# A condition attention rebuilt on quarters of the array, ahead of six attention and feed-forward layers

## The chip, the cores and the metric

The kernel runs on one core of a Trainium2 chip. The metric is the device time of one execution in microseconds, here 4098.75 us in the median of 3 runs before the change (4095.58 to 4098.83).

## The reference

The input x and the side input have 32 sequences of 128 tokens with 128 channels. A condition stage makes the input of the layers: 16 heads of 8 channels, queries from the side input, keys and values from x, a length mask over the keys, and for each query one more key and value, its own:

```python
q = (seq2 + b_self) @ Wq + bq                        # [32, 16 heads, 128 queries, 8]
k, v = (concat(seq1 + b_prev, seq2 + b_self) @ Wk + bk), (concat(seq1, seq2) @ Wv + bv)
score = concat(where(key < seq_len, q @ k[:128].T * SCALE, -inf), (q * k[128:]).sum(-1) * SCALE)
w = softmax(score)                                   # 129 entries per query
attn = w[:, :-1] @ v[:128] + w[:, -1:] * v[128:]
cond = attn @ Wo + bo
for i in range(6):                                   # the layers
    cond = local_attention_layer(shift(cond)) + cond # 16 heads of 64, windows of 32
    cond = ffn_layer(shift(cond)) + cond             # layer norm, gated, 341 hidden channels
out = x + cond
```

All of it is float32. (The names are shortened, biases and shifts left where they matter.)

## The kernel before

The program is written by hand, engine by engine: each engine has its own instruction stream, and the streams meet only at semaphores (`wait_ge`). Each engine works its stream strictly in the order written, so an instruction that waits holds everything behind it on that engine. Three pieces follow each other: the condition stage over 32 elements, six layers, and the sum with x. The change touches the first and the few constants that it needs. What the condition stage writes, `resid`, is read by the layers; GpSimd's `split_first` waits for all 64 half writes (`c_out`).

In the condition stage a program-order pipeline is three elements deep: in one turn an engine works on the front of element a, the scores of b and the back of c (`c_iteration` on each engine). For one element:

- The two inputs (`xin`, one buffer, loaded by SP as soon as the last ones are transposed) are transposed by TensorE (lines 339, 340), copied to SBUF by VectorE (L856), and get their added vectors on GpSimd (L1148).
- Queries and keys are projected with channels on the partitions, values with keys on the partitions (`c_project`, `c_project_values`).
- GpSimd makes `km` (L1157): the 128 keys copied 16 times, each copy zero outside one head's 8 channels, 128x2048 elements. With it a matmul with 128 rows of contraction gives the scores of four heads at once, queries on the partitions, 4 x 128 keys along the row (`c_scores`). A bf16 matmul of one row adds the mask.
- VectorE takes the maximum over the keys of four heads at once (L878) and combines it with the self score (L882). ScalarE makes the exponentials head by head, with the negated maximum as the bias (L658).
- TensorE transposes the 16 probability matrices (L374), ScalarE copies four at a time to SBUF (L670), and 16 matmuls with the whole 128x128 matrix as weights and 9 columns (8 values and a one, for the denominator) follow (`c_av_`).
- VectorE divides (L893 to L900), TensorE transposes the result, VectorE adds the value bias (L904), TensorE projects, VectorE writes both halves of `resid` (L909).

A float32 matmul shows up as two matmul instructions in the trace, a transpose as one. Matmul helpers are at line 326, so tiles name them. In the layers, two kinds of matmul use halves of the array: the scores (`qT`, `kT`: 64 rows of contraction, two heads side by side) and the values (`v`, `probT`: 64 columns).

Of the kernel before, what the change touches and what calls it, by code (L numbers as in the profile page):

```python
# [30 lines left out]
Seq = namedtuple("Seq", "it pos par place")  # L31


def build(nc, t):
# [14 lines left out]
    with ExitStack() as ctx:  # L49
# [24 lines left out]
        iota4 = sb("iota4", [1, HG, 128])  # L74
        ones_row = sb("ones_row", [1, 128], BF16)
# [7 lines left out]
        km = region[:, 4096:6144].rearrange("p (h n) -> p h n", h=HC)  # L83
# [30 lines left out]
        xin = sb("xin", [128, 2, D])  # L114
        cw = sb("cw", [128, 4, D])
        cb = sb("cb", [128, 6])
        leni = sb("leni", [1, B], I32)
        lenf = sb("lenf", [1, B])
        mrow = sb("mrow", [1, HG, 128], BF16)

        spare = hid_raw[:, :, :].rearrange("p a b -> p (a b)")
        sT = spare[:, 0:256].rearrange("p (a b) -> p a b", a=2)
        sbT = spare[:, 256:512].rearrange("p (a b) -> p a b", a=2)
        cq = spare[:, 512:640]
        ck = spare[:, 640:896].rearrange("p (a b) -> p a b", a=2)
        qk_self = spare[:, 896:1024]
        cnum = spare[:, 1024:1152].rearrange("p (a b) -> p a b", a=HC)
        cnum2 = spare[:, 1152:1280].rearrange("p (a b) -> p a b", a=HC)
        att = spare[:, 1280:1408].rearrange("p (a b) -> p a b", a=HC)
        attT = spare[:, 1408:1536]  # L130
        cv = sb("cv", [128, HC, DC + 1])
        cvs = sb("cvs", [128, HC, DC])
        nself = sb("nself", [128, HC])
        cmax = sb("cmax", [128, HC])
        cnm = sb("cnm", [128, HC])
        dself = sb("dself", [128, HC])
        eself = sb("eself", [128, HC])
        cden = sb("cden", [128, HC])
        crd = sb("crd", [128, HC])


        bank = [ctx.enter_context(nc.psum_tensor(f"bank{i}", [128, 512], F32)) for i in range(8)]
# [11 lines left out]
        ld_xin = sem("ld_xin")  # L154
# [54 lines left out]
        c_tx = sem("c_tx")  # L209
        c_sT = sem("c_sT")  # L210
        c_sbT = sem("c_sbT")
        c_qk = sem("c_qk")
        c_vp = sem("c_vp")
        c_qke = sem("c_qke")
        c_ve = sem("c_ve")
        c_km = sem("c_km")
        c_prod = sem("c_prod")
        c_self = sem("c_self")
        c_nself = sem("c_nself")
        c_mrow = sem("c_mrow")  # L220
        c_sc = sem("c_sc")
        c_red = sem("c_red")
        c_max = sem("c_max")
        c_prob = sem("c_prob")
        c_ptp = sem("c_ptp")
        c_pt = sem("c_pt")
        c_av = sem("c_av")
        c_ds = sem("c_ds")
        c_es = sem("c_es")
        c_tail = sem("c_tail")  # L230
        c_att = sem("c_att")
        c_ta = sem("c_ta")
        c_attT = sem("c_attT")
        c_wo = sem("c_wo")
# [7 lines left out]
        c_red2 = sem("c_red2")  # L242
# [27 lines left out]

        def later(q, k=1):

            return q.pos is None or q.pos >= k

        @block.sync
        def _(sp):
# [3 lines left out]
            sp.dma_start(iota4[:, :, :], t["c_iota"]).then_inc(ld_const, 16)  # L280
            sp.dma_start(leni[:, :], t["seq_len"]).then_inc(ld_cond, 16)
# [5 lines left out]
            def load_xin(n):  # L287
                sp.dma_start(xin[:, 0:1, :], t["x"][bass.ds(n, 1), :, :].rearrange("b t d -> t b d")).then_inc(ld_xin, 16)
                sp.dma_start(xin[:, 1:2, :], t["fside"][bass.ds(n, 1), :, :].rearrange("b t d -> t b d")).then_inc(ld_xin, 16)
# [13 lines left out]
            load_xin(0)  # L303
            load_attn(0)
            load_ffn(0)
            with sp.Fori(1, B) as n:
                sp.wait_ge(c_tx, n)
                load_xin(n)
# [15 lines left out]
        def _(pe):  # L324
# [10 lines left out]
            def c_transpose(n, first):  # L335
                pe.wait_ge(ld_xin, n * 32 + 32)
                if not first:
                    pe.wait_ge(c_nself, n)
                nc.tensor.transpose(PJ[0][:, 0:128], xin[:, 0, :], ident[:, :])
                nc.tensor.transpose(PJ[0][:, 128:256], xin[:, 1, :], ident[:, :]).then_inc(c_tx, 1)  # L340

            def c_project(n, first):
                pe.wait_ge(c_sbT, n + 1)
                if not first:
                    pe.wait_ge(c_qke, n * 2)
                mm(PJ[1][:, 0:128], cw[:, 0, :], sbT[:, 1, :])
                mm(PJ[1][:, 128:384], cw[:, 1, :], sbT[:, :, :].rearrange("p a b -> p (a b)")).then_inc(c_qk, 1)

            def c_project_values(n, first):
                pe.wait_ge(c_sT, n + 1)  # L350
                if not first:
                    pe.wait_ge(c_ve, n * 2)
                mm(TR[0][:, 0:128], sT[:, 0, :], cw[:, 2, :])
                mm(TR[0][:, 128:256], sT[:, 1, :], cw[:, 2, :]).then_inc(c_vp, 1)

            def c_self_scores(n):
                pe.wait_ge(c_prod, n + 1)
                mm(PJ[0][:, 256:256 + HC], qk_self[:, :], hsel[:, :]).then_inc(c_self, 1)

            def c_scores(m, g, first):  # L360
                if g == 0:
                    pe.wait_ge(c_mrow, m + 1)
                    pe.wait_ge(c_km, m + 1)
                if g >= 2 or not first:
                    pe.wait_ge(c_prob, m * 4 + g - 1)
                mm(SC[g % 2][:, :], ones_row[:, :], mrow[:, :, :].rearrange("p a b -> p (a b)"), stop=True, group=False)
                mm(SC[g % 2][:, :], cq[:, :], km[:, 4 * g:4 * g + 4, :].rearrange("p a b -> p (a b)"), start=False, group=False).then_inc(c_sc, 1)

            def c_probT(m, g, first):
                pe.wait_ge(c_prob, m * 4 + g + 1)  # L370
                if g or not first:
                    pe.wait_ge(c_pt, m * 4 + g)
                for k in range(HG):
                    last = nc.tensor.transpose(PT[:, k * 128:(k + 1) * 128], prob[:, g % 2, k, :], ident[:, :])  # L374
                last.then_inc(c_ptp, 1)

            def c_av_(m, g, first):
                pe.wait_ge(c_pt, m * 4 + g + 1)
                if g == 0:
                    pe.wait_ge(c_ve, m * 2 + 2)  # L380
                    if not first:
                        pe.wait_ge(c_tail, m * 3)
                for k in range(HG):
                    h = HG * g + k
                    last = mm(OB[:, 9 * h:9 * h + 9], probT[:, g % 2, k, :], cv[:, h, :])
                last.then_inc(c_av, 1)

            def c_transpose_out(m, first):
                pe.wait_ge(c_att, m + 1)
                if not first:  # L390
                    pe.wait_ge(c_out, m * 2)
                nc.tensor.transpose(TR[1][:, 0:128], att[:, :, :].rearrange("p a b -> p (a b)"), ident[:, :]).then_inc(c_ta, 1)
# [959 lines left out]
```

## Time and profile before

| | |
|---|---|
| median of 3 runs | 4098.75 us |
| profiled execution | 4095.39 us, span 4093.6 us |
| busy, share of the span | PE 94%, VectorE 81%, ScalarE 79%, GpSimd 65% |
| condition stage | about 10.5 to 673.5 us of the span |
| mean granted TensorE clock | 0.937 of full speed |

The span runs from the first to the last instruction. Busy time is an average over very different pieces, so the rows further down are taken from the condition stage by itself, or from a layer where the text says so. "Idle before" is what an engine waited just before an instruction, and the arrow names what ended the wait. The granted clock has two levels, 0.50 (1.2 GHz) and 1.00 (2.4 GHz); a value between them is a mean over a stretch with both.

### The profile page before, as it was taken

To read this page: it belongs to the slowest core of one execution; us is meant where nothing else is said; L and a number is where in the kernel's file an instruction comes from. 1 tells how busy PE (TensorE), PEld (TensorE's weight loads), DVE (VectorE), ACT (ScalarE), POOL (GpSimd) and SP (SyncE) were. 2 spreads that over 40 slices of the span, in tenths; PEclk is the share of its full clock that TensorE was granted. 3 is DMA by queue.
4 is the path that set the end of the run, shared out by engine and by line. 5 is a ranking of instruction groups with operands and counts; after the bars stand their busy time and mean duration, and the time that the engine had idled before them with its cause. 6 is when DMAs were issued, how large, how long until landed. Compare 5 with 4: busy or idle time off the path is not lost.

```text
span 4093.6 us, 103057 instructions
## 1 busy us (share of the span) xinstructions
PE 3851.3 (94%) x29456; PEld 3056.3 (75%) x29456; DVE 3335.6 (81%) x11595; ACT 3222.0 (79%) x10877; POOL 2652.6 (65%) x2704
## 2 busy tenths in 40 slices
PE   7888888999988999989999899999899998999997
PEld 4555555888867888758888678888588886788885
DVE  4444446999978999889999789998799997899986
ACT  2333335999968999859999679999599997799994
POOL 2222225888856888748888568887388886588870
PEclk8777778999999999999999999999899999999998
DMA  1000000000000000000000000000000000000001
GB/s 41 7 6 6 6 6 1 1 0 0 0 22 7 0 0 0 0 28 1 0 0 0 22 7 1 0 0 0 28 1 0 0 0 22 7 1 0 0 0 42
DMA packets 29401, 27.10 MB, mean 7 GB/s; under 512 B 5297, under 2 KB 26671, under 8 KB 28464
## 3 DMA queue, kind: packets, MB, share of 16 engines
q1 hardware_dynamic: 29232, 25.08, 2.0%
q8 instruction: 78, 1.28, 0.1%
q14 instruction: 91, 0.75, 0.1%
HBM read 22.98 MB, written 2.10 MB: 6 GB/s over the span
## 4 chain that ended last, share of the span: by engine, by line
PE 83%; DVE 6%; issue 5%; ACT 4%; POOL 1%; DMA 0%; SPq 0%; DVEq 0%; ACTq 0%; POOLq 0%
PE bank L326 65%; PE bank L456 9%; PE bank L499 8%; ACT prob L721 1%; DVE cnm L882 1%; DVE hid_raw L1044 1%; DVE resid L1067 1%; PE bank L374 1%; ACT gate L788 1%; DVE xr L1057 1%; DVE resid L909 0%; DVE cmax L878 0%; POOL region L1200 0%; DVE xn L1062 0%; ACT hid L797 0%
## 5 line engine op out<-in xcount | busy, mean ns | idle before, releaser
L721 ACT ACTIVATE prob<-prob,nmax 128x128 f32<-128x128 f32 x3072 | 1194.7, 395 | 2.9 <-DVE nmax L973 2.9
L1194 POOL TENSOR_TENSOR region<-region 128x512 f32<-128x512 f32 x768 | 986.5, 1285 | 310.7 <-DVE region L950 215.4
L326 PE MATMUL bank<-wqkv,xs 128*128 128x512 f32 x3456 | 1104.1, 429 | 35.4 <-issue 14.9
L950 DVE TENSOR_TENSOR region<-bank,tab 128x1024 f32<-128x1024 f32 x768 | 915.9, 1212 | 29.7 <-ACT region L704 20.1
L1204 POOL TENSOR_TENSOR prob<-prob,rl 128x512 f32<-128x512 f32 x768 | 800.4, 1042 | 158.5 <-DVE rl L979 157.1
L973 DVE CUSTOM_DVE_ANT_0 prob<-bank,maskf,rnorm 128x128 f32<-128x128 f32 x3072 | 878.2, 345 | 14.1 <-issue 14.1
L326 PEld LDWEIGHTS bank<-wqkv,xs 128*128 128x128 f32 x3456 | 573.2, 192 | 177.8 <-issue 78.4
L1200 POOL TENSOR_TENSOR region<-region,rnorm 128x512 f32<-128x512 f32 x384 | 401.3, 1046 | 299.4 <-ACT rnorm L710 299.4
L721 ACT ACTIVATION_READ_ACCUMULATOR prob<-prob,nmax 128x1 f32 x3072 | 592.6, 193 | 0.0
L956 DVE TENSOR_REDUCE ss<-region 128x8 f32<-128x512 f32 x768 | 519.0, 677 | 0.0
L704 ACT ACTIVATE region<-bank 128x512 f32<-128x512 f32 x768 | 455.9, 594 | 78.6 <-PE bank L326 53.6
L456 PE MATMUL bank<-ident,region 128*128 128x128 f32 x3072 | 472.7, 277 | 9.1 <-POOL region L1200 8.8
L499 PE MATMUL bank<-ident,prob 128*128 128x128 f32 x3072 | 470.3, 276 | 5.5 <-ACT probT L729 4.0
L326 PE MATMUL bank<-kT,qT 64*128 64x128 f32 x6144 | 446.2, 285 | 10.0 <-DVE nmax L973 7.3
L729 ACT COPY probT<-bank 128x512 f32<-128x512 f32 x768 | 446.6, 582 | 8.6 <-PE bank L499 8.6
L456 PEld LDWEIGHTS bank<-ident,region 128*128 128x128 f32 x3072 | 362.7, 141 | 95.9 <-issue 32.1
L326 PEld LDWEIGHTS bank<-kT,qT 64*128 64x128 f32 x6144 | 373.4, 187 | 69.2 <-issue 48.2
L326 PE MATMUL bank<-probT,v 128*64 128x128 f32 x6144 | 420.2, 279 | 4.8 <-issue 4.3
L326 PEld LDWEIGHTS bank<-probT,v 128*64 128x64 f32 x6144 | 327.8, 136 | 104.2 <-issue 104.2
L499 PEld LDWEIGHTS bank<-ident,prob 128*128 128x128 f32 x3072 | 354.7, 141 | 60.2 <-issue 10.2
L326 PEld LDWEIGHTS bank<-oT,wo 128*128 128x128 f32 x3072 | 372.3, 192 | 18.8 <-issue 3.0
L326 PE MATMUL bank<-oT,wo 128*128 128x128 f32 x3072 | 374.8, 275 | 1.7 <-DVE oT L985 1.7
(100 smaller groups left out, 5506.6 us busy)
## 6 DMA issues: line engine op xcount, KB each, us to landing
region<-in_Wqkv SPq DMA_DIRECT2D x6, 1536.0 KB, 6.3
wo<-in_Wo SPq DMA_DIRECT2D x6, 512.0 KB, 7.0
xin<-in_x SPq DMA_DIRECT2D x32, 64.0 KB, 1.7
xin<-in_fside SPq DMA_DIRECT2D x32, 64.0 KB, 1.9
out<-region SPq DMA_DIRECT2D x8, 256.0 KB, 2.3
w_raw<-in_W SPq DMA_DIRECT2D x6, 341.0 KB
w_raw<-in_W SPq DMA_DIRECT2D x6, 128.0 KB
w_raw<-in_W SPq DMA_DIRECT2D x6, 42.5 KB
```

What stands on the lines that cost most here:

```text
L326: return nc.tensor.matmul(out, lhsT, rhs, start=start, stop=stop, skip_group_check=not group)
L456: last = nc.tensor.transpose(to[:, k * 128:(k + 1) * 128], uv[:, c, 0, k * 128:(k + 1) * 128], ident[:, :])
L499: last = nc.tensor.transpose(PT[:, k * 128:(k + 1) * 128], prob[:, g, k, :], ident[:, :])
L704: nc.scalar.activation(sq[:, c, :], PJ[(2, 0, 3, 1).index(c) % 2][:, :], ACT.Square).then_inc(sq_done[c], 1)
L721: last = nc.scalar.activation(prob[:, g, k, :], prob[:, g, k, :], ACT.Exp, bias=nmax[:, g, k:k + 1], scale=-1.0, accum_out=lsum[:, g, k:k ...
L729: nc.scalar.copy(probT[:, g, :, :].rearrange("p a b -> p (a b)"), PT[:, :]).then_inc(probT_done[g], 1)
L950: nc.vector.tensor_tensor(uv[:, c, :, :].rearrange("p a (h d) -> p a h d", h=8), x, tb, ALU.mult).then_inc(rot_done[c], 1)
L956: nc.vector.tensor_reduce(ss[:, 8 * c:8 * c + 8], sq[:, c, :].rearrange("p (h d) -> p h d", h=8), AX.X, ALU.add).then_inc(ss_done[c], 1)
L973: last = nc.vector.tensor_tensor_reduce(prob[:, g, k, :], SC[g % 2][:, k * 128:(k + 1) * 128], maskf[:, :], rnorm[:, h:h + 1], -3.0 * NEG, ...
L1194: nc.gpsimd.tensor_tensor(u, u, w[:, :, ::-1, :], ALU.add).then_inc(add_done[c], 1)
L1200: nc.gpsimd.tensor_tensor(u, u, rnorm[:, 16 + 8 * i:24 + 8 * i].unsqueeze(2).to_broadcast([128, 8, DH]), ALU.mult).then_inc(knorm_done[i], 1)
L1204: nc.gpsimd.tensor_tensor(prob[:, g, :, :], prob[:, g, :, :], rl[:, g, :].unsqueeze(2).to_broadcast([128, HG, 128]), ALU.mult).then_inc(pr ...
```

## The change

The condition stage is written anew on all engines; the layers and the end are not touched. Per element:

- **Biases are folded.** b_prev and b_self go through the weights once, at the start (three matmuls, three VectorE operations), so inputs are copied once, by ScalarE, and get nothing added. The value bias goes through Wo into the output bias.
- **First scores, on quarters of the rows.** `km` holds the keys four times, not 16: copy j keeps of every 32 channels the 8 of head j in that quarter. Quarter r of the rows (channels 32r to 32r+31) then gives the scores of heads 4r to 4r+3 with 32 rows of contraction, in bank r. They serve the maxima alone, four VectorE reductions of 128x512.
- **Second scores, keys by queries.** The maxima, combined with the self scores, are transposed once (`c_turn_max`). For each j and quarter r one matmul computes the scores again, keys on the partitions and queries along the row, and a second one subtracts the maximum of each query (`sel` and `nmT`). ScalarE takes exponentials of 128x512 from the bank at once, with the length mask as the bias per partition. No probability is transposed.
- **Values, on quarters of the columns.** With keys on the partitions, the exponentials are the moving operand and 32 padded value columns the weights; each r writes its own 32 partitions, and four j add up. A second set of 16 matmuls with ones gives the denominators, already spread over the channels. The result has channels on the partitions, so the output projection follows without a transpose.
- **Self terms** are computed channel by channel as well (`same_head` spreads a self score over its 8 channels).
- GpSimd has no work in the stage; `split_attention(0)`, its twelve weight operations before the first layer, then stands first in its stream. `xin` has two buffers.

```diff
+        km = xr[:, :, :].rearrange("p a (j n) -> p a j n", j=4)
+        pT = probT
+        c_av = bank[4][:, 0:128]
+        c_l = bank[4][:, 128:256]
...
+            def c_scores(q):
+                pe.wait_ge(cq_done, q.n + 1)
+                pe.wait_ge(km_done, q.n + 1)
+                pe.wait_ge(prod_done, q.n + 1)
+                pe.wait_ge(cv_done, q.n + 1)
+                pe.wait_ge(mrow_done, q.n + 1)
+                if later(q):
+                    pe.wait_ge(es_done, q.n)
+                    pe.wait_ge(vself_done, q.n)
+                if later(q, 2):
+                    pe.wait_ge(c_out, q.n * 2 - 2)
+                for r in range(4):
+                    mm(bank[r][:, :], ones_row[32 * r:32 * r + 1, :], mrow[32 * r:32 * r + 1, q.par, :].unsqueeze(1).to_broadcast([1, 4, 128]), group=False)
+                for r in range(4):
+                    last = mm(bank[r][:, :], cq[rows(r), q.par, :], km[rows(r), q.par, :, :].rearrange("p j n -> p (j n)"), start=False, group=False)
+                last.then_inc(cs_done, 1)
...
+            def c_shifted(q):
+                pe.wait_ge(nmT_done, q.n + 1)
+                if later(q):
+                    pe.wait_ge(osum_done, q.n)
+                    pe.wait_ge(den_done, q.n)
+                for j in range(4):
+                    n = slice(128 * j, 128 * j + 128)
+                    for r in range(4):
+                        mm(bank[4 + r][:, n], km[rows(r), q.par, j, :], cq[rows(r), q.par, :], True, False, group=False)
+                    for r in range(4):
+                        last = mm(bank[4 + r][:, n], sel[rows(r), j, :], nmT[rows(r), q.par, :], False, True, group=False)
+                last.then_inc(shifted, 1)
...
+            def c_times_v(q):
+                for r in range(4):
+                    pe.wait_ge(pT_done[r], q.n + 1)
+                pe.wait_ge(cv_done, q.n + 1)
+                for j in range(4):
+                    for r in range(4):
+                        mm(c_av[rows(r), :], v_pad[:, q.par, r, 32 * j:32 * j + 32], pT[:, r, j, :], j == 0, j == 3, group=False)
+                for j in range(4):
+                    for r in range(4):
+                        last = mm(c_l[rows(r), :], ones_pad[:, 32 * j:32 * j + 32], pT[:, r, j, :], j == 0, j == 3, group=False)
+                last.then_inc(cav_done, 1)
...
+            def c_output(q):
+                pe.wait_ge(att_done, q.n + 1)
+                if q.pos is None or q.pos + 1 < B:
+                    pe.wait_ge(cmax_done[1], q.n + 2)
+                if q.pos is None or q.pos + 2 < B:
+                    pe.wait_ge(cv_done, q.n + 3)
+                mm(c_o, cw[:, 3, :], attT).then_inc(co_done, 1)
...
+            def c_exp(q, r):
+                act.wait_ge(shifted, q.n + 1)
+                act.wait_ge(lenb_done, q.n + 1)
+                if later(q):
+                    act.wait_ge(cav_done, q.n)
+                nc.scalar.activation(pT[:, r, :, :].rearrange("p j n -> p (j n)"), bank[4 + r][:, :], ACT.Exp,
+                                     bias=lenb[:, q.par:q.par + 1]).then_inc(pT_done[r], 1)
...
+            def c_keys(q):
+                dve.wait_ge(qk_psum, q.n + 1)
+                dve.wait_ge(cq_done, q.n + 1)
+                if later(q, 2):
+                    dve.wait_ge(shifted, q.n - 1)
+                nc.vector.scalar_tensor_tensor(out=km[:, q.par, :, :], in0=c_k[:, 0:128].unsqueeze(1).to_broadcast([128, 4, 128]), scalar=bias[:, 1:2],
+                                               in1=hsel4.unsqueeze(2).to_broadcast([128, 4, 128]), op0=ALU.add, op1=ALU.mult).then_inc(km_done, 1)
...
+            def c_quarter_max(q, r):
+                dve.wait_ge(cs_done, q.n + 1)
+                if later(q):
+                    dve.wait_ge(nm_done, q.n)
+                nc.vector.tensor_reduce(cmax[:, r, :], bank[r][:, :].rearrange("p (j n) -> p j n", j=4), AX.X, ALU.max,
+                                        negate=True).then_inc(cmax_done[r], 1)
...
+            def c_all_max(q):
+                for r in range(4):
+                    dve.wait_ge(cmax_done[r], q.n + 1)
+                dve.wait_ge(self_done, q.n + 1)
+                if later(q):
+                    dve.wait_ge(nmT_psum, q.n)
+                nc.vector.scalar_tensor_tensor(out=nm[:, :, 0:4], in0=c_ss.rearrange("p (r j) -> p r j", r=4), scalar=-1.0, in1=cmax,
+                                               op0=ALU.mult, op1=ALU.min).then_inc(nm_done, 1)
...
+            def c_denominator(q):
+                dve.wait_ge(cav_done, q.n + 1)
+                dve.wait_ge(es_done, q.n + 1)
+                if later(q):
+                    dve.wait_ge(rden_done, q.n)
+                nc.vector.tensor_tensor(den, c_l, esT, ALU.add).then_inc(den_done, 1)
...
+            def c_inverse(q):
+                dve.wait_ge(den_done, q.n + 1)
+                if later(q):
+                    dve.wait_ge(att_done, q.n)
+                nc.vector.reciprocal(rden, den).then_inc(rden_done, 1)
...
+            def c_add_self(q):
+                dve.wait_ge(vself_done, q.n + 1)
+                dve.wait_ge(cav_done, q.n + 1)
+                if later(q):
+                    dve.wait_ge(att_done, q.n)
+                nc.vector.tensor_tensor(osum, c_av, vself, ALU.add).then_inc(osum_done, 1)
...
+            def c_normalise(q):
+                dve.wait_ge(osum_done, q.n + 1)
+                dve.wait_ge(rden_done, q.n + 1)
+                if later(q):
+                    dve.wait_ge(co_done, q.n)
+                nc.vector.tensor_tensor(attT, osum, rden, ALU.mult).then_inc(att_done, 1)
```

One turn of each stream (element a is the newest, b the one before, c the oldest). TensorE: `c_turn(a)` (the two inputs transposed), `c_times_v(c)`, `c_values(a)`, `c_turn_max(b)`, `c_project(a)`, `c_values_self(b)`, `c_self_shifted(b)`, `c_output(c)`, `c_shifted(b)`, `c_scores(a)`, `c_self_scores(a)`. VectorE: `c_all_max(b)`, `c_mask_row(a)`, `c_denominator(c)`, `c_add_self(c)`, `c_inverse(c)`, `c_normalise(c)`, `c_keys(a)`, `c_mask_column(b)`, `c_weigh_self(b)`, `c_self_products(a)`, `c_write_resid(c)`, then `c_quarter_max(a)` for r = 1, 3, 2, 0. The order on ScalarE is: value copy and queries of the newer element, the exponential of the self scores and the four `c_exp` (r = 3, 1, 2, 0) of the older one, then the copy of the next inputs (`c_copy_x`) and of the transposed maxima (`c_copy_max`). `c_turn` waits for the maximum of quarter 1 (its bank is used again), `c_times_v` for all four exponentials, `c_output` for `c_normalise`, and `c_shifted` for the reads of bank 4. The loops run two elements per pass, with four turns written out before and two after them.

## Rows read from the trace of the kernel before

**Rows 1.** The page's 40 slices of the span: TensorE's granted clock, in tenths.
```profile
PEclk8777778999999999999999999999899999999998
```

**Rows 2.** Windows: stretch, length, busy per engine (instructions), PE clock, DMA share, GB/s.
```profile
10.50:673.50 663.00, 584.60 (x2400) 366.34 (x2400) 319.18 (x705) 228.00 (x737) 167.39 (x108) 0.72 0.03 10
673.50:4093.60 3420.10, 3266.73 (x27056) 2689.93 (x27056) 3015.70 (x10884) 2992.69 (x10139) 2485.04 (x2592) 0.98 0.02 6
```

**Rows 3.** Timeline of TensorE: start, length, engine, line, operation, idle time before.
```profile
95.66 0.45 PE L339 MATMUL bank<-ident,xin 128*128 128x128 f32 x1 [1.99 <-DVE nself L873]
136.62 0.45 PE L339 MATMUL bank<-ident,xin 128*128 128x128 f32 x1 [2.00 <-DVE nself L873]
```

**Rows 4.** Timeline of GpSimd where the layers start.
```profile
673.51 0.50 POOL L1184 TENSOR_TENSOR xs<-resid,one 128x128 fp32r<-128x128 f32 x1 [9.93 <-DVE resid L909]
```

**Rows 5.** Groups of the condition stage: busy us, mean ns, idle before it.
```profile
L326 PE MATMUL bank<-region,hid_raw 128*128 128x512 f32 x256 | 227.7, 987 | 0.0
L882 DVE TENSOR_TENSOR cnm<-cmax,nself 128x4 f32<-128x4 f32 x128 | 110.1, 860 | 4.4
L1157 POOL TENSOR_TENSOR region<-hid_raw,hsel 128x2048 f32<-128x2048 f32 x32 | 115.4, 3605 | 0.0
```

**Rows 6.** Timelines of TensorE's matmuls and weight loads, inside a layer, full clock.
```profile
899.99 1.09 PE L326 MATMUL bank<-probT,v 128*64 128x128 f32 x16
902.03 1.16 PE L326 MATMUL bank<-kT,qT 64*128 64x128 f32 x16
903.13 0.97 PE L326 MATMUL bank<-wqkv,xs 128*128 128x512 f32 x3
906.99 1.95 PE L326 MATMUL bank<-oT,wo 128*128 128x128 f32 x16
908.69 0.47 PE L326 MATMUL bank<-wqkv,xs 128*128 128x512 f32 x1
...
902.03 0.97 PEld L326 LDWEIGHTS bank<-kT,qT 64*128 64x128 f32 x16 [0.17 <-issue]
```

**Rows 7.** Windows of 10 ns: matmuls in flight of the row halves.
```profile
902.30:902.31 0.01, 0.01 (x4) 1.00 0.00 0
902.38:902.39 0.01, 0.01 (x6) 1.00 0.00 0
902.44:902.45 0.01, 0.01 (x4) 1.00 0.00 0
```

**Rows 8.** Timeline of TensorE: first scores, lower level, then upper level.
```profile
99.17 2.08 PE L326 MATMUL bank<-region,hid_raw 128*128 128x512 f32 x2
127.46 0.38 PE L326 MATMUL bank<-mrow,ones_row 1*128 1x512 bf16 x1
127.77 1.12 PE L326 MATMUL bank<-region,hid_raw 128*128 128x512 f32 x2
```

**Rows 9.** Groups by form, ScalarE, whole span.
```profile
L704 ACT ACTIVATE region<-bank 128x512 f32<-128x512 f32 x768 | 455.9, 594 | 78.6 <-PE bank L326 53.6
```

**Rows 10.** Groups by form, VectorE, whole span.
```profile
L979 DVE RECIPROCAL rl<-lsum 128x4 f32<-128x4 f32 x768 | 128.5, 167 | 6.2 <-ACT prob L721 4.9
L878 DVE TENSOR_REDUCE cmax<-bank 128x4 f32<-128x512 f32 x128 | 87.8, 686 | 249.3 <-PE bank L326 249.3
L1044 DVE SCALAR_TENSOR_TENSOR hid_raw<-bank,par,gate 128x512 f32<-128x512 f32 x96 | 67.6, 745 | 20.4 <-ACT gate L788 19.2
L900 DVE TENSOR_TENSOR hid_raw<-hid_raw,crd 128x128 f32<-128x128 f32 x32 | 9.9, 308 | 1.1
L896 DVE RECIPROCAL crd<-cden 128x16 f32<-128x16 f32 x32 | 8.1, 253 | 1.1
```

**Rows 11.** Windows of 1 us in the condition stage, columns as in rows 2.
```profile
111.00:112.00 1.00, 1.00 (x5) 0.38 (x4) 0.10 (x1) 0.00 (x0) 0.00 (x0) 0.58 0.00 0
117.00:118.00 1.00, 0.00 (x0) 0.00 (x0) 0.83 (x4) 1.00 (x5) 0.00 (x0) 1.00 0.00 0
118.00:119.00 1.00, 0.78 (x4) 0.57 (x5) 0.41 (x2) 0.58 (x2) 0.00 (x0) 0.83 0.00 0
```

More of the change, by code:

```diff
@@ L31 @@
 Seq = namedtuple("Seq", "it pos par place")
+Cond = namedtuple("Cond", "n pos par half")
 def build(nc, t):
@@ L269, in closing, with c_opening, c_steady @@
             return [Seq(base + (n - s), None, (n - s) % 2, n - s) if n - s < B else None for s in range(STAGES)]
+        TURNS = 3
+        def c_opening(n):
+            return [Cond(n - s, n - s, (n - s) % 2, (n - s) // 2) if 0 <= n - s < B else None for s in range(TURNS)]
+        def c_steady(n, j, side):
+            return [Cond(n - s, None, (side - s) % 2, j + (side - s) // 2) for s in range(TURNS)]
         def later(q, k=1):
@@ L332, in mm3 @@
                 return mm(out, lhsT(1), rhs(0), False, stop)
[L335 to L386, printed above, removed]
@@ new lines, in _ @@
+            pe.wait_ge(ld_cond, 176)
+            pe.wait_ge(ld_const, 80)
+            mm(c_mT[:, 0:2], cw[:, 0, :], cb[:, 4:6])
+            mm(c_mT[:, 2:4], cw[:, 1, :], cb[:, 4:6])
+            mm(c_mT[:, 4:6], cw[:, 3, :], cb[:, 2:4]).then_inc(fold_psum, 1)
+            pe.wait_ge(const_dve, 11)
+            pe.wait_ge(fold_done, 3)
+            for n in range(4):
+                c_iteration(c_opening(n))
+            with pe.Fori(2, B // 2) as j:
+                for side in range(2):
+                    c_iteration(c_steady(pe.snap(j * 2 + side), j, side))
@@ L443, in project @@
+            for n in range(B, B + 2):
+                c_iteration(c_opening(n))
             def project(q, c):
@@ L688, in copy_qT @@
+            act.wait_ge(fold_done, 3)
+            for n in range(4):
+                c_iteration(c_opening(n))
+            with act.Fori(2, B // 2) as j:
+                for side in range(2):
+                    c_iteration(c_steady(act.snap(j * 2 + side), j, side))
+            for n in range(B, B + 2):
+                c_iteration(c_opening(n))
             def copy_qT(q, i):
@@ L944, in rotate @@
+            for n in range(4):
+                c_iteration(c_opening(n))
+            with dve.Fori(2, B // 2) as j:
+                for side in range(2):
+                    c_iteration(c_steady(dve.snap(j * 2 + side), j, side))
+            for n in range(B, B + 2):
+                c_iteration(c_opening(n))
             def rotate(q, c):
```

506 lines of the change are left out of this document (252 added, 254 removed).

## The prediction

> **What bounds the kernel now.** I read the 40 slices first: the granted clock sits at 0.7 to 0.8 in the first seven slices and near full speed after them [rows 1]. Cut there, the span is two pieces: a condition stage of 663.0 us with TensorE at a mean clock of 0.72, and 3420.1 us of layers that the change leaves as they are [rows 2]. The first piece begins with the first transpose of an input, at 10.5. In steady state that transpose is back two elements later, 136.62 - 95.66 = 40.96 us, so 20.5 us per element, 32 of them [rows 3]. The layers start when GpSimd's first split follows the last condition write: it had been idle for 9.93 us, so nothing else held it [rows 4]. The stage's length is the end's delay, one for one.
>
> Inside it the scores stream all 16 heads with 128 rows of contraction though a head has 8 of them: 227.7 us, 7.1 per element, in one group [rows 5]. The values run one head at a time, a whole weight load for nine columns. And a DVE operation on 128x4 elements takes 860 ns in the mean: one of its four per element runs beside GpSimd's key product of 3605 ns [rows 5]. The self scores' negation stands behind it on DVE, and until that ends, TensorE is idle for 1.99 us before the next transpose [rows 3].
>
> **The change, part by part.** I call "record" one matmul instruction of the trace: an fp32 matmul is two, a transpose one.
>
> *Removed*: the 16 transposes of probabilities and their four copies, the 32 records of 9 columns, the scores over all 128 rows, and all of GpSimd's work in the stage. Nothing runs beside DVE any more except the twelve weight splits, which move from the end of the stage to its start; they were not last before and are not after.
>
> *Values and second scores.* Each is 32 matmuls, 64 records of 128 columns: the values on four column quarters, the second scores on four row quarters. Before has the same thing on halves, at the full clock [rows 6]: 16 records on row halves take from 902.03 to the next start at 903.13, 69 ns each; 16 on column halves last 0.07 us less, so 64 to 65 ns; 16 records on the whole array take 906.99 to 908.69, 106 to 107 ns. Ten-nanosecond windows show how: the number in flight goes from 4 to 6 and back, two at a time [rows 7]. Two halves start together, once per 110 ns, so the pitch is set by the pass (107 ns) and not by the issue. If four quarters start together too, it is 27 ns; the halves pay 9 to 14 ns above their ideal 55, and with that surcharge quarters cost 40. From the other side, if only two go together it stays at 64 to 69, and if none, at 107. I take 40 ns: 64 x 0.040 = 2.56 us for each of the two. Changing the tiling costs a pause of 0.17 us before the first weight load [rows 6], and the last record's result comes after its pitch: the 16 on the whole array last 1.95, 0.25 beyond the next start; I take 0.17, between that and nothing.
>
> By the Trainium skill, "TensorE: Matmul & The Clock Gate", section "Measured speedup vs the span model", four row tiles of 512 columns gave 3.07 times the rate of one; an estimate from that page alone would be 107 / 3.07 = 35 ns, and 128 x 5 ns = 0.6 us less per element than my sum. The trace shows halves only, at 1.55 to 1.67 times; the sum goes by the rows.
>
> *First scores*: four bf16 mask rows and eight records of 512 columns on row quarters. One mask row takes 0.31 us until the next record starts, two 512 records 1.12 [rows 8]: four wide 0.31 + 1.12 = 1.4, in pairs 2.9, one by one 5.7.
>
> *ScalarE*: four exponentials of 128x512 read from PSUM, 0.594 each by the nearest row [rows 9], 2.38 together in place of 16 small ones; four small copies more, off the path.
>
> *DVE* [rows 10]: the maxima stay four of 0.69, now back to back. New behind the values: sum of the denominators, self values added, reciprocal, product, on 128x128 each. The 128x128 product takes 0.31. The reciprocal was never so wide: 167 ns for 4 elements, 253 for 16, so 7.2 ns per element and 0.253 + 112 x 0.0072 = 1.06 us for 128. Its lower bound is the product's 0.31; I take 1.06, since the slope is its own. Chain: 3 x 0.31 + 1.06 = 1.99. Head-masked keys move from GpSimd (3.6 us) to one DVE operation of 128x512, 0.75 by its nearest row.
>
> *The loop.* In the order in which PE must go round: second scores end, then exponentials 0.17 + 2.38 = 2.55 (under them run the first scores, 1.4, one maximum, 0.69, and the two transposes, 0.3: 2.4, nearly as long, so either one growing shows at once); tiling change and values 0.17 + 2.56 + 0.17 = 2.90; DVE chain 1.99 (beside it PE does projections, self terms and the transposed maxima, some 15 pitches of 107 ns, 1.6, hidden with 0.4 to spare); output projection and tiling change 0.21 + 0.17 = 0.38; second scores 2.56. Sum 10.4 us per element. DVE's keys, self products and weighing of the self values (0.75 + 0.3 + 0.3) sit under the second scores; if these got faster than 1.4, the keys would be late next. Waits added to the first scores queue the self scores and the next transposes behind them on PE; the ones added to DVE (denominator behind the values) queue the next keys, counted above. SP's loads are now two elements ahead.
>
> *Stage*: 34 turns; thirty are whole, the two that fill and two that drain I count as 2.2, 32.2 x 10.4 = 335 us. The start moves from 10.5 to about 12: the folded biases are six tiny records and three DVE operations, 1.5 us. 12 + 335 = 347 against 673.5: 326 us less. From the profiled execution, 4095.4 (span 4093.6 and 1.8 around it): 3769. It lies 3.4 below the median of the runs, 4098.75, so for the median I say **3772 us**.
>
> **The clock** decides how far this holds. In the element that I looked at it fell to 1.2 GHz (0.50) some two thirds into the microsecond 118 to 119, after a whole one without a matmul, and it rose in the last sixth of 111 to 112, in which PE was busy throughout [rows 11]. At the lower level two 512 records take 2.08 us, not 1.12 [rows 8]. After the change the longest pauses in my loop are 0.4 (DVE chain) and about 0.9 (first maximum, partly filled by the self scores). In the layers, where PE pauses are rare, the mean is 0.98 [rows 2]. I expect mostly the upper level.
>
> **Rivals.**
> *Quarters go in pairs only.* For it: no row shows more than two together. Against: the pairs' pitch is a pass, not an issue limit. Pitch 64 to 69; first scores 2.9, and with the pause, maximum and transposes 4.0 in place of 2.55; loop 4.0 + 4.4 + 2.0 + 0.4 + 4.4 = 15.2; stage 12 + 489 = 501; 3926 us.
>
> *The lower clock for about half of the stage*, with quarters side by side. For it: TensorE stops several times per element. Wholly at 1.2 GHz the loop is 4.0 + 5.8 + 3.2 (PE's own projections are then longer than the DVE chain) + 0.8 + 5.1 = 18.9; half of each is 14.6; stage 482; 3907 us.
>
> *Weight loads of 128 columns queue up.* The second scores load 128 columns of weights for each record of 32 rows. If these loads went one at a time at the whole array's pitch, second scores take 64 x 0.107 = 6.85 and the loop 14.7; 3910 us. Against it: on row halves 16 such loads take 0.97 us, 61 ns each [rows 6]. This is what the Trainium skill has in "TensorE: Matmul & The Clock Gate", section "LDWEIGHTS (loading the stationary operand)": the load's time goes by columns, and a 32x128 load is as long as a 128x128 one. By that rule alone the values, with 32 columns, would be quick and the second scores not; the halves in the trace agree only in part, since loads of different halves overlap there.
>
> *Slower: the quarters run one after another*, in the values, second scores and first scores. Pitch 107, first scores 5.7: loop 6.8 + 7.2 + 2.0 + 0.4 + 6.9 = 23.3; stage 762; 4187 us. The line is crossed where the loop reaches (673.5 - 12) / 32.2 = 20.5, at a mean pitch of about 94 ns; pairs at the lower clock (2 x 64) would cross it as well. For it: the count of records per element rises from 2400 / 32 = 75 [rows 2] to 159 (counted in the diff), and at 107 ns each the added ones cost more than what goes. Against: halves do overlap [rows 7].
>
> *The stage gets no shorter*: that takes a new wait of 10 us per element, for which I see no place in the loop.
>
> **How the numbers follow.** Forecast 0.50; pairs 0.20; lower clock 0.16; weight loads 0.05; slower 0.07; no change 0.02. The low end: pitch 27 and a reciprocal of 0.31 give a loop of 10.4 - 1.7 - 0.75 = 8.0 and 3694 us; both at once is unlikely, so I stop at 3715. The high end takes in pairs and half of the lower clock with room, 3945. Within 0.2% (8 us, what a measurement of this kernel can tell from no change) lies only the last case: faster 0.91, same 0.02, slower 0.07.
>
> **What would show it.** The two-element distance of the x transposes halves, to about 21 us. Sixteen records of the values or second scores start within 0.65 us: in fours. If in twos, 1.1. The 128x128 reciprocal stands near 1.06. Exponentials follow the second scores at once, and the idle time before the values is ended by ScalarE, that before the output projection by DVE. PEclk in the stage is above 0.9. The layers keep 3420 us within 10; if they don't, or if a loop is bound by DVE or an instruction fetch, the forecast is wrong in kind.

## The result and the profile after

The changed kernel takes 3735.8 us in the median of 4 runs (3735.5 to 3736.3), against 4097.9 for the kernel before on the same chip (4 runs): 0.9117 of it, 95% interval 0.9102 to 0.9133. Forecast was 3772, in 3715 to 3945. The profiled execution took 3736.0, with a span of 3733.8.

Cut where the layers start, as in [rows 2], and GpSimd's first split as in [rows 4]; then TensorE's granted clock as in [rows 1]:

```profile
30.00:312.20 282.20, 253.84 (x4972) 201.75 (x4971) 198.61 (x498) 120.21 (x278) 3.78 (x4) 0.99 0.05 14
312.20:3733.80 3421.60, 3268.45 (x27056) 2690.49 (x27056) 3016.69 (x10884) 2994.17 (x10139) 2484.65 (x2592) 0.98 0.02 6
```
```profile
312.25 0.50 POOL L1284 TENSOR_TENSOR xs<-resid,one 128x128 fp32r<-128x128 f32 x1 [278.32 <-DVE resid L1031]
```
```profile
PEclk9999999999999999999999999999999998999998
```

The layers begin at 312.2 where they began at 673.5, 361.3 us earlier, and then take 1.5 more. So the whole gain is in the condition stage, and its clock is now 0.99, not 0.72.

One element of the changed loop, TensorE's timeline from one set of second scores to the next. The rows carry the names of the buffers that the stage borrows: `hid_raw,xr` are the second scores and `hid_raw,gate` the subtracted maxima, `xr,hid_raw` the first scores; `probT,prob` are the values and `probT,gate` the denominators; `cw` are projections, and `gate,cw` is the output projection.

```profile
105.60 0.50 PE L365 MATMUL bank<-hid_raw,xr 32*128 32x128 f32 x8
105.93 0.40 PE L365 MATMUL bank<-hid_raw,gate 32*128 32x128 f32 x8
106.15 0.40 PE L365 MATMUL bank<-hid_raw,xr 32*128 32x128 f32 x8
...
107.49 0.40 PE L365 MATMUL bank<-mrow,ones_row 1*128 1x512 bf16 x4
107.71 1.04 PE L365 MATMUL bank<-xr,hid_raw 32*128 32x512 f32 x8
...
110.21 1.08 PE L365 MATMUL bank<-probT,prob 128*32 128x128 f32 x32
111.11 1.06 PE L365 MATMUL bank<-probT,gate 128*32 128x128 f32 x32
112.09 0.49 PE L365 MATMUL bank<-cw,hid_raw 128*128 128x128 f32 x2
...
114.02 0.49 PE L365 MATMUL bank<-gate,cw 128*128 128x128 f32 x2
114.44 0.50 PE L365 MATMUL bank<-hid_raw,xr 32*128 32x128 f32 x8
```

and in the same stretch the four exponentials on ScalarE, and VectorE's maxima and chain behind the values:

```profile
107.73 2.42 ACT L743 ACTIVATE probT<-bank,gate 128x512 f32<-128x512 f32 x4 [2.33 <-PE bank L365]
```
```profile
108.81 2.48 DVE L982 TENSOR_REDUCE gate<-bank 128x4 f32<-128x512 f32 x4 [1.80 <-PE bank L365]
...
112.23 0.29 DVE L999 TENSOR_TENSOR hid_raw<-bank,hid_raw 128x128 f32<-128x128 f32 x1 [0.48 <-PE bank L365]
112.44 0.28 DVE L1019 TENSOR_TENSOR gate<-bank,gate 128x128 f32<-128x128 f32 x1
112.64 0.94 DVE L1005 RECIPROCAL gate<-hid_raw 128x128 f32<-128x128 f32 x1
113.67 0.29 DVE L1026 TENSOR_TENSOR gate<-gate 128x128 f32<-128x128 f32 x1
```

The loop goes round as forecast: second scores (105.60), exponentials when they end (107.73), values when those end (110.21), the chain (112.23), output projection when it ends (114.02), second scores (114.44). A turn is 8.84 us, against 20.5 in [rows 3]. Between 30 and 287 us the weight loads waited for ScalarE's exponentials before the values, and for VectorE's product before the output projection, once in each of 29 turns (us in total, times, longest):

```profile
PEld bank L365 <- ACT probT L743: 9.8, 29, 0.4
PEld bank L365 <- DVE gate L1026: 6.9, 29, 0.3
```

Eight records start per 0.223 us (the mean of the seven steps from 105.93 to 107.49), 28 ns each. Windows of 10 ns show the number in flight going up four at a time, where [rows 7] had two:

```profile
106.00:106.01 0.01, 0.01 (x8) 1.00 0.00 0
106.06:106.07 0.01, 0.01 (x12) 1.00 0.00 0
```

### The profile page after: what moved, and what is told of

Its sections match the earlier page's. It is cut to its first block, busy times and chain, and to the rows that moved or that the text cites. A ratio compares the mean times of both kernels' runs of the same rounds, so it can differ in the third digit from the quotient of the medians.

```text
span 3733.8 us, 107155 instructions
## 1 busy us (share of the span) xinstructions
PE 3538.1 (95%) x32150; PEld 2903.0 (78%) x32150; DVE 3225.2 (86%) x11410; ACT 3120.4 (84%) x10429; POOL 2498.5 (67%) x2608
## 4 chain that ended last, share of the span: by engine, by line
PE 80%; ACT 4%; DVE 4%; issue 3%; POOL 1%; DMA 0%; DVEq 0%; ACTq 0%; POOLq 0%; SPq 0%
PE bank L365 61%; PE bank L521 9%; PE bank L564 9%; ACT prob L811 2%; DVE resid L1190 1%; DVE hid_raw L1167 1%; ACT gate L878 1%; POOL region L1300 1%; DVE xr L1180 1%; DVE region L1073 0%; DVE xn L1185 0%; ACT region L794 0%; ACT hid L887 0%; ACT v L806 0%; DMA region<-in_x 0%
```

## Experiments

**How much of the gain is the clock?** The kernel before, with nine matmuls on the identity where TensorE waited 2 us per element:

```diff
                 if a is not None and b is not None:
+                    for k in range(9):
+                        mm(OB[:, 256:384], ident[:, :], ident[:, :])
```

> The kernel before, with nine float32 matmuls of the identity with itself (18 records, 1.9 us at the upper clock, result unused) at the end of TensorE's turn, where it stood idle for 2 us per element. Question: how much of the 361 us that the stage lost is the granted clock (0.72 before, 0.99 after) and how much the new arrangement. Theory A: the idle time let the clock fall; with it filled the clock stays up, the first scores take 1.37 per group of four heads and not 2.54, and the old arrangement needs about 16 us per element: 4096 - 32 x 4.5 = 3950 us, so 145 of the 361 are clock. Theory B: the clock falls for another reason (single columns of weights, transposes), the fillers change nothing or cost time: 4096 or more, up to 4120.

Measured: 3936.4 (3934.4 to 3938.3), 0.9612 [0.9596, 0.9628] of before. The scores run at the upper level, 654 ns against 987 in [rows 5], and an element takes 15.27 us (transposes at 97.90 and 113.17); the clock of the stretch from 100 to 300 is 0.99:

```profile
L326 PE MATMUL bank<-region,hid_raw 128*128 128x512 f32 x256 | 146.3, 654 | 0.0
```

Work added to TensorE took 161 us off, 14 more than expected. So of the changed kernel's 361 about 161 could be had by keeping TensorE at work, and about 200 are the new work itself, 15.3 to 8.9 us per element.

**Do quarters have to stand side by side?** Three orders of the same matmuls: pairs of quarters through all j (`pairs`), one quarter through all j before the next (`one_by_one`), and the latter for one of the two groups only (`cols_single`: values; `rows_single`: second scores). The order of issue is all that the edits change; no wait keeps the next quarter from starting early, and the rows below show that it does. The edit in the second scores, for pairs:

```diff
-                for j in range(4):
-                    n = slice(128 * j, 128 * j + 128)
-                    for r in range(4):
+                for together in ((0, 1), (2, 3)):
+                    for j in range(4):
+                        n = slice(128 * j, 128 * j + 128)
+                        for r in together:
```

and for single quarters, against `pairs`:

```diff
-                for together in ((0, 1), (2, 3)):
+                for together in ((0,), (1,), (2,), (3,)):
```

> The values and the second scores are put in an order in which only two quarters can be in flight: quarters 0 and 1 through all four j, then 2 and 3. My theory (quarters start four at a time, one pass of 107 to 110 ns for all four, 28 ns per record): pitch 55 instead of 28, so 128 x 0.027 = 3.5 us per element on the path, 33 turns, +113 us: 3849 us, and the loop goes from 8.9 to 12.3 us. Rival, the pitch is set by the issue of instructions and not by the array: no change, 3736. Rival, a pair costs what it costs in the layers (64 to 69 ns): 128 x 0.039 = 5.0 per element, 3900 us.

Measured: 3798.8 (3793.6 to 3802.6), 0.9266 [0.9251, 0.9282]: slower than four abreast, by half of what I expected. TensorE's timeline, second scores and then values:

```profile
128.87 0.39 PE L365 MATMUL bank<-hid_raw,gate 32*128 32x128 f32 x4
129.09 0.39 PE L365 MATMUL bank<-hid_raw,xr 32*128 32x128 f32 x4
...
134.57 1.21 PE L365 MATMUL bank<-probT,prob 128*32 128x128 f32 x26 [0.15 <-ACT probT L746]
135.62 0.28 PE L365 MATMUL bank<-probT,prob 128*32 128x128 f32 x2
135.65 0.28 PE L365 MATMUL bank<-probT,gate 128*32 128x128 f32 x2
135.72 0.28 PE L365 MATMUL bank<-probT,prob 128*32 128x128 f32 x2
...
136.99 0.49 PE L365 MATMUL bank<-cw,hid_raw 128*128 128x128 f32 x2
```

Two row quarters run four records per 0.22 us (128.87, 129.09), 55 to 56 ns each, as expected. The column quarters take 134.57 to 136.99 for 64, 38 ns each in the mean, but that is not the price of two: the pair of `prob` starts every 0.11 us (135.62, 135.72), which is 55 ns each, and a pair of `gate` starts between (135.65). The first pair of the denominators runs beside the last pair of the values, so four quarters are in flight for part of the time. That is most of why the run lost only half of what was expected.

> The same two groups of matmuls with each quarter through all four j before the next one, so nothing runs side by side in them (the first scores still do). Theory: pitch 107 instead of 28, 128 x 0.079 = 10.1 us per element, loop 19, 33 turns: +334, about 4070 us, nearly the time of the kernel before (4098): the rearrangement without the side by side is worth next to nothing. Rival, it is the removed transposes, copies and waits that bring the gain, and the tiling hides behind them: less than a third of it lost, below 3860.

Measured: 4096.2 (4081.8 to 4099.9), 0.9993 [0.9982, 1.0004]: the same as the kernel before. The rebuilt stage is worth nothing if its quarters are issued one after another. A turn takes 20.2 us in the mean of 29, more than the longer groups explain. The clock is part of it, and the next two ask through which group:

> The second scores alone take their row quarters one after another; the values keep four side by side. At the full clock 64 records of 111 ns in place of 1.89 us, 5.2 us more per element: 3736 + 34 x 5.2 = 3913. With everything one by one, an element took 20.3 us, though the two groups' added lengths explain only 8.9 + 5.2 + 2.6 = 16.7; the other 3.6 were the lower clock. Theory A, single row quarters are what lets the clock down: 3913 + 34 x 3.6 = about 4035, and granted clock near 0.7. Rival B, single column quarters are: 3913 at a clock above 0.95.

> The values alone take their column quarters one after another, 64 records of 70 ns in place of 1.88 us, 2.6 us more per element. Theory A (single row quarters let the clock down, columns don't): 3736 + 34 x 2.6 = 3825, clock above 0.95. Rival B (single column quarters let it down): 3825 + 34 x 3.6 = about 3945, clock near 0.75.

Measured, one run each: 3998.1 and 3812.2, turns of 17.1 and 11.2 us in the mean of 29. TensorE's timeline with single row quarters, and ScalarE's exponentials there; then the values with single column quarters:

```profile
99.92 0.48 PE L365 MATMUL bank<-hid_raw,xr 32*128 32x128 f32 x2
...
101.14 0.38 PE L365 MATMUL bank<-hid_raw,gate 32*128 32x128 f32 x2
101.37 0.49 PE L365 MATMUL bank<-hid_raw,xr 32*128 32x128 f32 x4
...
102.81 0.49 PE L365 MATMUL bank<-hid_raw,xr 32*128 32x128 f32 x4
...
110.45 1.94 PE L365 MATMUL bank<-probT,prob 128*32 128x128 f32 x32
...
114.02 0.80 PE L365 MATMUL bank<-cw,hid_raw 128*128 128x128 f32 x2
```
```profile
106.95 2.42 ACT L744 ACTIVATE probT<-bank,gate 128x512 f32<-128x512 f32 x4 [6.87 <-PE bank L365]
```
```profile
108.89 2.13 PE L365 MATMUL bank<-probT,prob 128*32 128x128 f32 x29
...
110.86 0.27 PE L365 MATMUL bank<-probT,prob 128*32 128x128 f32 x1
110.89 0.27 PE L365 MATMUL bank<-probT,gate 128*32 128x128 f32 x1
110.97 0.27 PE L365 MATMUL bank<-probT,prob 128*32 128x128 f32 x1
...
113.15 0.49 PE L365 MATMUL bank<-cw,hid_raw 128*128 128x128 f32 x2
```

A quarter by itself starts one record per 0.11 us in both: two from 101.14 to 101.37 on the rows, one from 110.86 to 110.97 on the columns. But the next quarter does not wait for the one before to end. On the rows its first records stand beside the last ones of a run of 16 (four in place of two at 101.37 and 102.81), so 16 records take 1.44 us, 90 ns each. On the columns a run has only 8 records, and a record of the next quarter (110.89) starts between two of the last one for much of the run: 64 take 108.89 to 113.15, 67 ns each. So neither run has its quarters strictly alone, and 90 and 67 are means of one and two quarters in flight.

The clock with single row quarters (length, PE busy, clock), from a turn's second scores on, and the microseconds in which it fell and rose; then with single column quarters:

```profile
99.90:105.40 5.50, 5.50 (x59) 1.00 0.01 3
105.40:114.00 8.60, 8.36 (x89) 0.51 0.06 15
...
105.00:106.00 1.00, 1.00 (x12) 0.77 0.00 0
115.00:116.00 1.00, 1.00 (x6) 0.61 0.00 0
```
```profile
100.00:200.00 100.00, 93.62 (x1418) 1.00 0.04 11
```

Theory A holds for these two orders: 3998 is nearer to its 4035 than to the 3913 of rival B, and 3812 nearer to its 3825 than to 3945. TensorE ran the second scores without a gap (5.50 of 5.50), and towards their end the clock fell to 1.2 GHz; it came back in 115 to 116, in projections on the whole array. First scores, self scores and values of this element ran at the lower level. With single columns it stayed at 1.00. Whether rows against columns makes the difference, or one quarter in flight against mostly two, these runs don't tell: none has column quarters strictly alone. From the start of the second scores to the exponentials single rows take 7.03 us (99.92 to 106.95) against 2.13 (105.60 to 107.73): 4.9 of the 8.2 us that a turn is longer (17.1 less 8.9), the end of it already at the lower level. The other 3.3 come behind that, at the lower level: the values take 3.57 us (110.45 to 114.02) for 1.88. So about 3.3 us per element or more go with the lower clock.

**Is the chain behind the values on the path?** The reciprocal twice, the second result unused; then no reciprocal (the product takes the denominators themselves, so the output is not divided):

```diff
                 nc.vector.reciprocal(rden, den).then_inc(rden_done, 1)
+                nc.vector.reciprocal(spare2[:, 1344:1472], den)
```
```diff
-                nc.vector.reciprocal(rden, den).then_inc(rden_done, 1)
...
-                nc.vector.tensor_tensor(attT, osum, rden, ALU.mult).then_inc(att_done, 1)
+                nc.vector.tensor_tensor(attT, osum, den, ALU.mult).then_inc(att_done, 1)
```

> A second reciprocal of the same 128x128 tile, into unused space, stands ahead of the real one on VectorE. Theory (the VectorE chain behind the values is on the path): +0.94 per element, 33 turns, +31 us: 3767. Rival, the chain is hidden under TensorE's projections: no change, 3736.

> The reciprocal is left out: the product takes the denominators themselves, so the values are not divided. Theory: the chain gets 0.94 shorter, but TensorE's own projections and self terms beside it are only 0.2 to 0.3 shorter than the chain and are late next: 6 to 10 us less, 3726 to 3730. Rival, nothing else is near the path: -31 us, 3705. Rival, the chain is hidden already: no change.

Measured: 3758.9 (3756.4 to 3761.1) and 3720.9 (3720.2 to 3721.8). Twice costs 23 us, 8 less than expected: a turn grows by 0.81 (9.69 in the mean of 29, for 8.88) for 0.94 of work, nearly one for one. Without it a turn is 8.57, only 0.3 shorter, because TensorE's own work is next; the layers begin at 301.3, 11 us earlier, near the 6 to 10 of the first theory, and the rest of the 15 us is not in the stage. In that kernel the output projection follows the self terms without a wait:

```profile
102.65 0.61 PE L365 MATMUL bank<-hid_raw,prob 128*128 128x128 f32 x4
103.10 0.39 PE L365 MATMUL bank<-gate,cw 128*128 128x128 f32 x2
```

The forecast's "hidden with 0.4 to spare" is this 0.3: TensorE's work beside the chain ends about that long before it (its weight loads wait 6.9 / 29 = 0.24 us for the product in the changed kernel).

**Can the chain be shortened?** The write of `resid` moved from VectorE to ScalarE (`resid_act`); the self terms added on TensorE by identity matmuls, two of 128 columns, in place of two VectorE sums (`self_on_pe`); both together (`both`); both with one matmul of 256 columns (`both_wide`), beside the changed kernel again. The added matmuls write bank 4, so in these three the exponential of bank 4 comes first and they wait for it. In `self_on_pe` and `both` the bank is opened twice, and the result lacks part of the self terms; in `both_wide` it has them all. That the second opening is the reason is argued from this, not shown. The edits, the second cut to its main lines and the third against `both`:

```diff
-                    nc.vector.tensor_scalar(r, c_o[h, :].unsqueeze(1), bias[h, 3:4], None, ALU.add).then_inc(c_out, 1)
+                    nc.scalar.activation(r, c_o[h, :].unsqueeze(1), ACT.Identity, bias=bias[h, 3:4]).then_inc(c_out, 1)
```
```diff
-                nc.vector.tensor_tensor(osum, c_av, vself, ALU.add).then_inc(osum_done, 1)
-                nc.vector.tensor_tensor(den, c_l, esT, ALU.add).then_inc(den_done, 1)
...
+                mm(c_av, ident[:, :], vself, True, False, group=False)
+                mm(c_l, ident[:, :], esT, True, False, group=False)
```
```diff
-                mm(c_av, ident[:, :], vself, True, False, group=False)
-                mm(c_l, ident[:, :], esT, True, False, group=False)
+                mm(c_both, ident[:, :], self_both, True, False, group=False)
```

> The changed kernel with the last two operations per element (output bias and write of both halves, 0.72 us) moved from VectorE to ScalarE, ahead of the exponentials, where ScalarE waits anyway. Theory: two loops are nearly equally long, one over TensorE and ScalarE (second scores, exponentials, values, VectorE chain, output: 8.84 us), one over VectorE and the first scores (6.96 us of VectorE, the first scores, hand-overs: 8.6). Shortening the second alone changes nothing: 3736, within 5 us. Rival, VectorE's loop is the bound: -0.6 per element, 3716.

> The self terms of values and denominators are added by TensorE (two matmuls with the identity into the two accumulators, 0.43 us, before the next inputs' transposes, where it waits for ScalarE and VectorE), and VectorE's two additions of 0.28 go. Theory: 0.55 less in the chain behind the values, of which the projections beside it let through 0.3 as without the reciprocal: -10 to -18 us, 3718 to 3726. Rival, the four records delay transposes and values by as much: no change.

> Both edits together. Theory: the same as the self terms alone or a few us more, since the second loop had 0.25 us to spare and the first gives up 0.3 to 0.5: 3712 to 3722. Rival (VectorE bound): clearly more than the sum of the two alone.

> The whole computation again, with the output write on ScalarE and both self terms (denominator and value side by side) brought into the bank by one identity matmul of 256 columns in place of two of 128. If what the shorter VectorE chain gives is lost to the added matmul and to the wait for the first exponential, as in the last experiment, 3732 within 4. If the two separate matmuls had been the loss, a period of 8.5 us in every turn and 3736 - 34 x 0.35 = 3724.

> The changed kernel itself, beside the other three on the same chip, so that a difference of a few microseconds can be told: 3736 within 2 by every theory.

Measured: `resid_act` 3733.5 (3731.4 to 3734.3), as expected: VectorE's total is not the bound. `self_on_pe` 3742.3 (3738.6 to 3746.8) and `both` 3731.9 (3729.6 to 3733.5): both expectations missed. In the profile of `self_on_pe` the layers begin at 309.2, 3 us earlier than in the changed kernel, and take 3430.1 in place of 3421.6, so what that execution is slower by is not in the edited stage. `both_wide` 3729.4 (3728.8 to 3734.8), 0.9105 [0.9092, 0.9117], within 4 of 3732 as its first theory had it, the changed kernel beside it 3733.0 (3732.1 to 3734.6), 0.9115 [0.9102, 0.9127]. The intervals overlap, so no version was found that measurably beats the changed kernel. In `both_wide` the transposes come at 101.21, 109.76, 118.91, 127.45: turns of 8.55 and 9.15 alternate. What differs most is the wait before the added matmul, 0.24 us in the second of these rows:

```profile
109.24 0.68 PE L366 MATMUL bank<-hid_raw,ident 128*128 128x256 f32 x2
...
118.40 0.67 PE L366 MATMUL bank<-hid_raw,ident 128*128 128x256 f32 x2 [0.24 <-issue]
```

One turn has the gain, 0.3 us; the other loses it at the place where a pass of the two-element loop begins (the transposes at 118.91 are those of element 12, counted from 0, the first of a pass). That this is the loop's own branch is argued from place and period, not shown.

## Why the prediction was right, step by step

The loop's terms, in us, from one start to the next in the rows of 105.60 to 114.44:

| | forecast | measured |
|---|---|---|
| second scores, 64 records | 2.56 | 1.89 |
| exponentials (107.49 to 110.21) | 2.55 | 2.72 |
| values, with the tiling change (110.21 to 112.09) | 2.90 | 1.88 |
| chain on VectorE (112.09 to 114.02) | 1.99 | 1.93 |
| output and tiling change | 0.38 | 0.42 |
| sum | 10.4 | 8.84 |

- **Mechanism.** The order of the loop and each releaser came as told: ScalarE before the values, VectorE before the output (29 waits each, above), the chain's cover of TensorE work with little to spare. Four quarters start together, as the sum supposed. The start is 12.02 (forecast 12).
- **The mis-sized term is the pitch**: "with that surcharge quarters cost 40". Four quarters cost 28 ns, next to the 27 given for four that start together. That is 0.67 in the second scores; in the values 1.02, of which the records are 0.77, and the rest is pause and landing that fall elsewhere: 0.14 of it stands before VectorE's first sum.
- **Where the surcharge came from.** It was no part of the pitch in the halves either. The prediction reads two of them starting together per 110 ns, which is 55 ns each. Eight such starts are 0.88 of the group's 1.10 us; the other 0.22 comes once per group, at its ends, where the tiling changes (in that trace 0.21 us pass between the first two starts and again from the last to the next group). The prediction spread it over 16 records as 9 to 14 ns and then added 0.17 for the tiling change as well. In the changed loop the pause shows once: the first eight second scores take 0.33 us (105.60 to 105.93), each eight after them 0.223.
- **The estimate beside the sum.** By the Trainium skill, "TensorE: Matmul & The Clock Gate", section "Measured speedup vs the span model", the estimate was 35 ns. The measured 28 is 3.8 to 4.0 times the rate of one (107 to 111 ns), where that page has 3.07 for 512 columns, and it decides.
- **Exponentials**: 2.42 for four, 0.605 each (forecast 0.594 each); the wait before the first is 0.24, not 0.17.
- **Reciprocal**: 0.94 (forecast 1.06, by the slope of [rows 10]); with three operations of 0.29 the chain's rows last 1.73. The experiments show it on the path. That the chain's sum is so near, 1.93 for 1.99, is luck: 0.26 less work, and 0.20 of landing and hand-over that the forecast did not have there.
- **The ends** were counted too short, and by luck that hid part of the miss. The first two turns fill at the lower clock (transposes of 0.45, against 0.30 later), and the last ones drain with nothing beside them:

```profile
12.02 0.45 PE L378 MATMUL bank<-ident,xin 128*128 128x128 f32 x1 [0.61 <-issue]
...
29.64 0.30 PE L378 MATMUL bank<-ident,xin 128*128 128x128 f32 x1
...
287.27 0.30 PE L378 MATMUL bank<-ident,xin 128*128 128x128 f32 x1
...
305.69 1.69 PE L365 MATMUL bank<-probT,prob 128*32 128x128 f32 x32 [2.54 <-ACT probT L743]
```

 From 12.0 to 312.2 are 300.2 us, less 30 turns of 8.88 (the mean of 29 between 29.64 and 287.27) 33.8, 3.8 turns and not 2.2. The loop's error is 32.2 x 1.54 = 50 us down, the ends' 1.6 x 8.84 = 14 up: together 36, and the stage ended 35 earlier than forecast (312 for 347).
- **The clock** was judged rightly (0.99), but what it is worth was not priced: 161 of the 361 us. For the forecast nothing hung on it, since the old stage stood as measured.
- **Rivals.** Pairs would not have cost 64 to 69 ns but 55 to 56. "One after another" has its place: issued so, the stage ends where it did before (677.1 for 673.5). The mean pitches at the upper level were below the 107 that I gave, 90 on the rows and 67 on the columns, but the clock fell as well. *Weight loads queue up* is refuted: four abreast cost 28 ns with 128 columns of weights as with 32, and a single quarter starts one record per 0.11 us with either. By the Trainium skill, "TensorE: Matmul & The Clock Gate", section "LDWEIGHTS (loading the stationary operand)", a load's time goes by its columns, and 32 rows load as long as 128. The load rows of the changed kernel agree in kind, 186 ns in the mean for 32x128, 192 for 128x128 and 109 for 128x32, but loads overlap (64 of 186 ns stand in the 1.89 us of the second scores), so the pitch does not follow them:

```profile
L365 PEld LDWEIGHTS bank<-hid_raw,xr 32*128 32x128 f32 x928 | 36.8, 186 | 3.5
L365 PEld LDWEIGHTS bank<-probT,prob 128*32 128x32 f32 x928 | 23.6, 109 | 9.8 <-ACT probT L743 9.8
L365 PEld LDWEIGHTS bank<-hid_raw,prob 128*128 128x128 f32 x116 | 15.3, 192 | 0.0
```

- **Not tried**: exponentials by j beside the values, which would put two of the longest terms side by side. The values write a bank that ScalarE would still be reading. Nor was a single column quarter held alone, or the price of the clock in the old stage taken apart from the added work.

## What to carry to other kernels

When a contraction or an output has 32 rows or columns, count the order of issue as part of the design: the inner loop over the quarters, not over the tiles, was worth 360 us here, pitch and clock together. When a price per record is taken from a short group, look at the starts of single records: a pause at the group's ends, divided by its records, looks like a higher pitch (here 64 to 69 ns for 55). And look at which quarters are in flight before an order of issue is read as a price of one or two. Before a stage is rebuilt, look at its granted clock: filling one 2 us pause gave 161 us without touching the work.

## What was not expected of the hardware

- Four quarters start their fp32 records of 128 columns together, four per 0.11 us and 28 ns each, on rows and on columns alike; in a single quarter one record starts per 0.11 us. So side by side was worth the whole factor of four.
- Issued one quarter after another, the next quarter still starts before the one before has ended: 90 ns per record on the rows in runs of 16, 67 ns on the columns in runs of 8.
- The granted clock fell to 1.2 GHz while TensorE ran row quarters one after another without a pause (0.77 in 105 to 106, 0.51 from 105.4 to 114), and stayed at 1.00 with column quarters one after another, of which two were often in flight.
